# A fused attention and dynamic-convolution kernel: TensorE's order of strided convolution, attend, convolution units and kernel norm, with the orders of VectorE, ScalarE and GpSimd to match

### Which function is being tuned?

```python
def _L0_conv_ref(x, w_phi, w_theta, w_g, w_mask):          # logits, softmax, attention
    phi1 = softmax(_conv1x1(x, w_phi).reshape(b, -1), axis=1).reshape(b, c, n)
    g1 = softmax(_conv1x1(x, w_g).reshape(b, -1), axis=1).reshape(b, c, n)
    theta = _conv1x1(x, w_theta).reshape(b, c, n)
    att = einsum('bcn,bdn->bcd', g1, phi1)
    y = einsum('bcd,bdn->bcn', att, theta)
    return einsum('bihw,oi->bohw', y.reshape(b, ic, h, w), w_mask)

def _L1_conv_ref(x, w_qk, weight, temperature):            # a kernel made from the image
    qk = conv(x, w_qk, stride (3, 3), 'VALID')             # strided convolution
    q, k = split(qk, 2); q = l2norm(q); k = l2norm(k)
    attn = correlation of padded q with k at 5 x 5 shifts
    ak = conv(attn, weight, 'VALID')
    ak = ak / max(norm(ak), EPS)                           # kernel's norm
    kern = weight[None] + ak * temperature
    return relu(conv(x, kern, 3 x 3, padding 1))           # per image

x = x + _L0_conv_ref(_gn(x), ...)                          # _gn: per channel, mean and variance
x = x + _L1_conv_ref(_gn(x), ...)
return x
```

### What was edited?

TensorE's list: `strided_conv` of both runs stands ahead of `attend` instead of behind and around it, with 9 units ahead of it instead of 8 (17 in all). The turns of q and k, the apply rounds and the units between them are placed anew; `column_mean` of y stands ahead of `kernel_norms`. VectorE finishes chunks 1, 5 and 6 at other places and takes y's moments ahead of the kernel's norm. ScalarE evicts the last pair of x1 chunks ahead of the correlation. GpSimd takes y's root ahead of the kernel's.

```diff
@@ -642,23 +642,24 @@
                     pe.wait_ge(max_across, per(t, 1, 1))
                     nc.tensor.matmul(ps_max, const("ones", 1), gmx[:], start=True, stop=True
                                      ).then_inc(max_spread, 1)
-                fill(8)
+                fill(9)
                 idle(7)
-                if first:
-                    attend(t)
                 if kern:
                     if first:
                         pe.wait_ge(logit_out, per(t, CHUNKS, CHUNKS))
-                    strided_conv(k, 1 - slot, (0,))
-                if first:
+                    strided_conv(k, 1 - slot)
+                if first:
+                    attend(t)
                     pe.wait_ge(part_done, per(t, 1, 1))
                     nc.tensor.matmul(ps_den, const("ones"), part2[:], start=True, stop=True
                                      ).then_inc(den_done, 1)
                 if kern:
-                    strided_conv(k, 1 - slot, (1,))
+                    pe.wait_ge(qk_out, per(k, 2, 2))
+                    turn(k, (0, 1), range(QB))
                 if not kern:
                     pe.wait_ge(weights_in, 16)
                     idle(1)
+                fill(1)
                 if first:
 
                     pe.wait_ge(att_out, per(t, 1, 1))
@@ -666,22 +667,17 @@
                                      ).then_inc(y1_done, 1)
                 if ahead:
                     column_mean(0, x_own, t + 1, x_mean)
-                fill(2)
-                if kern:
-                    pe.wait_ge(qk_out, per(k, 2, 2))
-                    turn(k, (0, 1), range(QB))
+                if kern:
+                    pe.wait_ge(q_halo, per(k, 32, 32))
+                    pe.wait_ge(q_dup, per(k, 2, 2))
+                    turn(k, (2,), (-2, -1, QB, QB + 1))
+                fill(1)
                 if first:
                     pe.wait_ge(y1_out, per(t, 1, 1))
                     nc.tensor.matmul(ps_z, weight("theta", 64), y1_sb[:], start=True, stop=True
                                      ).then_inc(z_done, 1)
                 fill(1)
-                fill(1)
-                if kern:
-                    pe.wait_ge(q_halo, per(k, 32, 32))
-                    pe.wait_ge(q_dup, per(k, 2, 2))
-                    turn(k, (2,), (-2, -1, QB, QB + 1))
-                    fill(1)
-
+                if kern:
                     if ahead:
                         pe.wait_ge(x_vareps, per(t + 1, 1, 1))
                     pe.wait_ge(qk_sq2, per(k, 1, 1))
@@ -693,35 +689,30 @@
                 next(applied, None)
                 next(applied, None)
                 if kern:
-                    idle(3)
-                if kern and first:
-                    next(applied, None)
-                    next(applied, None)
                     fill(1)
+                next(applied, None)
+                next(applied, None)
+                if kern:
+                    idle(2)
                 if kern:
                     pe.wait_ge(k_shifted, per(k, 128, 128))
                     correlate()
-                next(applied, None)
-                if kern:
                     correlate_last()
-                next(applied, None)
-                if not first:
-                    fill(1)
+                fill(1)
+                if kern:
+                    correlate_weight(k)
+                if not kern:
+                    idle(3)
+                if first:
+                    column_mean(1, y_own, t, y_mean)
+                fill(1)
                 if kern:
                     idle(1)
-                    correlate_weight(k)
-                    fill(1)
+                    if first:
+                        pe.wait_ge(y_vareps, per(t, 1, 1))
                     kernel_norms(k)
-                    fill(1)
-                if not kern:
+                    fill(3)
                     idle(2)
-                if first:
-                    if kern:
-                        pe.wait_ge(knrm_max, per(k, 1, 1))
-                    column_mean(1, y_own, t, y_mean)
-                fill(2)
-                idle(1)
-                if kern:
                     place_kernel(k)
                 fill(CHUNKS * K)
 
@@ -928,12 +919,12 @@
                 if first:
                     dve.wait_ge(logit_out, per(t, CHUNKS, CHUNKS))
                     V.tensor_reduce(mx2[:], mx[:], AX.X, ALU.max).then_inc(max_own, 1)
-                turn_logits(0)
+                finish(1)
                 if first:
                     dve.wait_ge(max_turned, per(t, 1, 1))
                     V.tensor_reduce(gmx[:], ps_maxT.rearrange("p (j t o) -> p t j o", t=2, o=IC), AX.XY, ALU.max
                                     ).then_inc(max_across, 1)
-                finish(1)
+                turn_logits(0)
                 if first:
                     dve.wait_ge(max_spread, per(t, 1, 1))
                     V.tensor_scalar(neg_max[:], ps_max, -1.0, None, ALU.mult).then_inc(max_ready, 1)
@@ -944,10 +935,8 @@
                 turn_logits(3)
                 if ahead:
                     dve.wait_ge(x_loaded[1 - slot], slot_loads(t + 1, 1 - slot))
-                    x_stats_bn(1 - slot, range(0, 2))
+                    x_stats_bn(1 - slot, range(0, 3))
                 finish(4)
-                if ahead:
-                    x_stats_bn(1 - slot, range(2, 3))
                 if first:
 
                     dve.wait_ge(exp_done, per(t, 2 * PIECES, 2 * PIECES))
@@ -975,7 +964,6 @@
                     dve.wait_ge(z_done, per(t, 1, 1))
                     V.scalar_tensor_tensor(apply_w[:], const("fold"), std_x[slot][:], ps_z, ALU.mult, ALU.add
                                            ).then_inc(apply_ready, 1)
-                finish(5)
                 if kern:
 
                     dve.wait_ge(qk_sq, per(k, 1, 1))
@@ -998,18 +986,20 @@
 
                     y_link(x1_stats_bn(range(6, CHUNKS)))
                     own_stats(1, y_link, y_own)
-                finish(6)
+                finish(5)
+                if first:
+                    moments(1, t, y_link, y_mean, mean[1], y_vareps)
                 if kern:
                     kernel_norm(k)
-                    make_kernel(k)
-                if first:
-                    moments(1, t, y_link, y_mean, mean[1], y_vareps)
-                if kern:
-                    spread_kernel(k, 1 - slot)
                 if first:
                     dve.wait_ge(y_rstd, per(t, 1, 1))
                     V.scalar_tensor_tensor(neg_mr[:], mean[1][:], -1.0, rstd[1][:], ALU.mult, ALU.mult
                                            ).then_inc(y_neg, 1)
+                if kern:
+                    make_kernel(k)
+                finish(6)
+                if kern:
+                    spread_kernel(k, 1 - slot)
                 finish(7)
 
             run_steps(setup, step)
@@ -1120,13 +1110,13 @@
                 take_x1(0)
                 take_x1(1)
                 take_x1(2)
+                take_x1(3)
                 if kern:
                     act.wait_ge(qk_scaled, per(k, 1, 1))
                     act.wait_ge(corr_done, per(k, 1, 1))
                     A.activation(corr_sb[:], ps_corr, ACT.Copy, scale=qk_scale[:]).then_inc(corr_out, 1)
                     A.activation(corr_last_sb[:], ps_corr_last, ACT.Copy, scale=qk_scale[:]
                                  ).then_inc(corr_out, 1)
-                take_x1(3)
                 if kern:
                     square_kernel(k)
                     spread_kernel(k, 1 - slot)
@@ -1153,9 +1143,10 @@
                     inverse_root(rstd[0][:], vareps[0][:], x_vareps, t + 1, x_rstd)
                 if kern:
                     inverse_root(inv_nrm[:], nrm[:], nrm_max, t - 1, nrm_inv)
+                if first:
+                    inverse_root(rstd[1][:], vareps[1][:], y_vareps, t, y_rstd)
+                if kern:
                     inverse_root(kinv[:], knrm[:], knrm_max, t - 1, knrm_inv)
-                if first:
-                    inverse_root(rstd[1][:], vareps[1][:], y_vareps, t, y_rstd)
 
             run_steps(setup, step)
```

More of the change, by code:

```diff
@@ L703, in step @@
                     correlate()
-                next(applied, None)
+                    correlate_last()
+                fill(1)
                 if kern:
-                    correlate_last()
-                next(applied, None)
-                if not first:
-                    fill(1)
+                    correlate_weight(k)
[4 more added lines that the diff above has]
+                fill(1)
                 if kern:
                     idle(1)
-                    correlate_weight(k)
-                    fill(1)
+                    if first:
+                        pe.wait_ge(y_vareps, per(t, 1, 1))
                     kernel_norms(k)
-                    fill(1)
-                if not kern:
+                    fill(3)
                     idle(2)
-                if first:
-                    if kern:
```

(15 more changed lines are left out.)

### Where does the old version spend its time?

The page is one execution under the profiler, slowest core; times in us unless marked ns, Lnnn a source line. Parts: engine busy times, 40 slices in busy tenths (PEclk is TensorE's granted clock), DMA queues, the critical chain, the costliest instruction groups (busy, mean ns, idle before and its releaser), DMA issues.

```text
span 494.9 us, 8369 instructions
## 1 busy us (share of the span) xinstructions
PE 449.1 (91%) x3388; PEld 188.1 (38%) x3388; DVE 294.3 (59%) x713; ACT 205.3 (41%) x403; POOL 25.1 (5%) x37
## 2 busy tenths in 40 slices
PE   5896998999988999799989999899889997789995
PEld 2352343624352334334352335243533443235431
DVE  6788774389347946686638844892578045823321
ACT  1043745364445625472527443644356153512100
POOL 1000001000010001000100010000100000000000
PEclk9999997999998999999998999999989998879998
DMA  8902932656187806791497329760529050502154
GB/s 238 197 0 60 216 67 76 127 107 151 39 191 166 192 4 170 171 201 45 111 221 170 87 64 210 163 152 27 137 57 199 3 153 7 119 9 44 44 110 102
DMA packets 51858, 56.98 MB, mean 115 GB/s; under 512 B 5686, under 2 KB 42444, under 8 KB 50892
## 3 DMA queue, kind: packets, MB, share of 16 engines
q1 hardware_dynamic: 51820, 56.45, 50.7%
HBM read 17.95 MB, written 16.78 MB: 70 GB/s over the span
## 4 chain that ended last, share of the span: by engine, by line
PE 76%; DVE 13%; ACT 7%; issue 2%; POOL 1%; ACTq 0%; POOLq 0%
PE conv_ps L438 33%; PE wide L504 12%; PE mats L524 6%; PE conv_ps L625 5%; ACT x L1117 4%; PE wide L557 4%; PE wide L490 3%; DVE bn L905 3%; PE mats L541 3%; PE wide L514 2%; PE mats L530 2%; DVE band L870 2%; PE conv_ps L453 2%; DVE kern_sb L808 1%; DVE conv_w L817 1%
## 5 line engine op out<-in xcount | busy, mean ns | idle before, releaser
L438 PE MATMUL conv_ps<-band,conv_w 128*64 128x512 f32 x768 | 187.8, 622 | 2.3 <-DVE conv_w L817 1.1
L438 PEld LDWEIGHTS conv_ps<-band,conv_w 128*64 128x64 f32 x768 | 50.6, 140 | 99.7 <-issue 82.9
L750 DVE SCALAR_TENSOR_TENSOR x<-conv_ps,x 128x512 f32<-128x512 f32 x64 | 43.7, 683 | 45.4 <-PE conv_ps L438 45.0
L905 DVE BATCH_NORM_STATS2 bn<-x 128x6 f32<-128x512 f32 x64 | 40.2, 682 | 50.5 <-ACT x L1117 50.3
L504 PE MATMUL wide<-band,weight_sb 128*64 128x462 f32 (+1 forms) x192 | 61.0, 780 | 3.8 <-DVE band L870 3.8
L1101 ACT ACTIVATE raw<-raw,neg_max 128x512 f32<-128x512 f32 x64 | 45.5, 711 | 43.9 <-DVE neg_max L939 38.6
L1034 ACT ACTIVATE band<-x,neg_mr,rstd 64x4096 f32<-64x4096 f32 x15 | 57.1, 3805 | 8.2 <-DVE neg_mr L1011 5.5
L1117 ACT ACTIVATE x<-wide,mean_x 128x512 f32<-128x512 f32 x64 | 39.7, 688 | 26.1 <-PE wide L557 25.2
L857 DVE TENSOR_SCALAR_CACHE_REDUCE raw<-wide 128x512 f32<-128x512 f32 x64 | 40.3, 686 | 6.5 <-PE wide L490 6.4
L1056 ACT COPY qk<-wide 128x168 f32<-128x168 f32 (+1 forms) x48 | 10.5, 291 | 77.6 <-PE wide L504 77.6
L776 DVE BATCH_NORM_STATS2 bn<-xin 128x6 f32<-128x512 f32 x64 | 39.6, 676 | 2.6 <-DMA xin<-x 2.6
(11 more groups left out here) (103 smaller groups left out, 361.9 us busy)
## 6 DMA issues: line engine op xcount, KB each, us to landing
out<-x SPq DMA_DIRECT2D x128, 128.0 KB, 2.5
band<-band SPq DMA_DIRECT2D x29, 503.8 KB, 6.2
xin<-x SPq DMA_DIRECT2D x28, 512.0 KB, 9.1
kT<-kT SPq DMA_DIRECT2D x14, 196.0 KB
kT<-kT_ends SPq DMA_DIRECT2D x14, 196.0 KB
xin<-x SPq DMA_DIRECT2D x8, 192.0 KB, 4.2
weight_sb<-weights SPq DMA_DIRECT2D x1, 816.5 KB, 8.3
xin<-x SPq DMA_DIRECT2D x4, 128.0 KB, 5.0
```

Source lines behind the costliest of these rows:

```text
L438: mm = nc.tensor.matmul(conv_ps[64 * h:64 * h + 64, c % CONV_BANKS, :], conv_w[slot][:, h, kw, :], band[slot][h][:, PPC * c:PPC * (c + 1), ...
L750: V.scalar_tensor_tensor(y, conv_ps[:, c % CONV_BANKS, :].rearrange("p (g w) -> p g w", w=W), 0.0, y, ALU.max, ALU.add).then_inc(y_out, 1)
L905: ins = V.bn_stats(bn[1][:, n, :], x1[t % 3][:, PPC * n:PPC * (n + 1), :])
```

### How long did it take before?

| | |
|---|---|
| median of 3 runs | 498.46 us (497.98 to 501.07) |
| the profiled execution, time | 496.74 us |
| its span in the trace | 494.9 us |
| mean granted clock | 0.966 |
| TensorE matmuls (PE) busy | 449.1 us, 91% |
| VectorE (DVE) busy | 294.3 us, 59% |
| ScalarE (ACT) busy | 205.3 us, 41% |
| chain that ended last | PE 76%, DVE 13%, ACT 7%, issue 2% |
| L438, the units' matmuls | 187.8 us in 768 instructions (192 units) |
| DMA, mean | 115 GB/s |

### What was predicted before the run?

TensorE was taken to bound the kernel, so only its waits could shrink: 4.2 + 5.0 + 2.8 + 1.3 = 13.3 us, less about 2, leaving 11.5 us. Predicted 487.0 us, range 483.5 to 492.5.

### What happened to the run time?

Run time went down by 5.0%.

| | before | after |
|---|---|---|
| median | 498.22 us (4 runs, 495.47 to 501.07) | 473.12 us (4 runs, 472.44 to 475.05) |
| ratio | | 0.950, 95% interval 0.944 to 0.956 |
| profiled execution, time and span | 496.74, 494.9 us | 475.05, 473.3 us |
| TensorE matmuls busy | 449.1 us | 439.8 us |
| TensorE not busy (span less busy) | 45.8 us | 33.5 us |

The kernel is 25.1 us faster by the medians, 21.7 us by the two profiled executions (the one of after is the slowest of its four). The page of after: busy time, and the granted clock in 40 slices.

A forecast was written before the change was run, and what follows sets the result against it.

The forecast's parts named there:

- The four waits: TensorE waits at place_kernel 8.3, correlate_weight 5.0, third apply round 4.2, column_mean 2.8 us; 20.3 us together over seven steps.
- the 13.3 forecast before deductions: Sum of expected gains at TensorE's waits: 4.2 + 5.0 + 2.8 + 1.3 = 13.3 us.
- place_kernel was forecast to wait 1.0 us per step: Behind kernel_norms, place_kernel's wait shrinks only in part: 1.0 us stays per step, 7 of 8.3 us; 1.3 us gained.
- The step therefore shortens only by TensorE's own gaps.: Whole middle step: TensorE busy 48.87 of 52.04 us, work unchanged and only reordered, so only its idle gaps can shrink.
- The deduction of 2 us: About 2 us taken off for one more work switch per step and the first such step lacking units for gaps.
- the prediction's sentence that the halo copies should be ready: Attend and strided convolution only change places; exponentials and halo copies should both be ready by then; no cost given.
- The extra switch cost per step: One more switch between convolution and other work per step, counted within the deduction of about 2 us.
- The way to the other side: Unit behind correlate_last waits 2.5 us in six steps for chunk 5's finish: 15 us back, about 502 us; slower 0.03.

### Why was the prediction right in direction and less than half in size?

The measured outcome, 498.22 to 473.12 us, comes mainly from TensorE's gaps late in each of the six middle steps, which two edits together close: TensorE's idle time fell from 45.8 to 33.5 us, 2.17 us in a middle step. ScalarE evicts the last pair of x1 ahead of the correlation: with that alone put back (and the one chunk finish that would have waited for it put back as well) the kernel takes 494.06 us; the chunk finish by itself was not run. And two convolution units stand where TensorE had waited: with those two put back it takes 483.11 us. The front of TensorE's list, which is the strided convolution ahead of attend and what follows up to the norm of q and k, brings 2.7 us by itself: with it alone changed the kernel takes 495.41 us, against 498.08 us for the kernel before beside it. The kernel's norm order brings nothing once the eviction is early (473.27 us without it). The prices of single undoings, 20.9, 10.0, 5.2 (front undone, 478.34 us) and 0.2 us, add to 36 and not to 25, since the parts lean on each other. Taking y's column mean ahead of the norm costs a wait of 1.9 us per step if x1's eviction is late, and the 5.2 holds a wait of 0.5 us per step that the front undone makes itself. VectorE's other moves (chunk 1's finish, the statistics of x in one run) were never undone alone, and what they are worth stays open.

Point by point:

- **The four waits.** The prediction took 20.3 us of waits and let 7 us stay. In the profiled executions 8.3 us stay, and TensorE's whole idle time fell by 12.3 us (45.8 to 33.5), near the 13.3 forecast before deductions. place_kernel was forecast to wait 1.0 us per step and waits 0.95. This part was right.
- **"The step therefore shortens only by TensorE's own gaps."** This step failed. TensorE's busy time fell by 9.3 us (449.1 to 439.8) with the same 3388 matmuls, and the sum had no term for it. At full clock it is 0.99 us per step, 5.9 us in six. Part of it is waiting that a row counts as busy: the last two apply rounds took 2.25 us for 32 matmuls behind x1's evictions and take 1.95 with a unit ahead of them (2.25 again with the unit taken out); the second half of the logits took 1.76 and takes 1.57. The front gives another 0.34 us per step, as the kernel with the front alone changed has 48.81 us of busy time in a step against 49.15. Under 0.2 us per step is left. Of the other 3.4 us of busy time, 3.0 are the half-clock stretches of the next point.
- **The clock.** The prediction had no term for it either. In before the granted clock fell to 0.50 three times in the middle of the run, each 1.3 to 1.7 us behind place_kernel's wait, and those steps took 53.1 to 53.4 us against 52.3; after has no such stretch there. That is some 3 us of the 21.6 by which the spans differ. The page of before shows it, as three 8s among the 9s in the middle of its clock row, and a window per step shows it plainly; both were there to be read. The Trainium skill, in "TensorE: Matmul & The Clock Gate", section "Part 1: The HAM clock gate", says that the clock follows how busy TensorE has recently been. These traces agree as far as they go: falls to 0.50 in the middle of a run came in kernels with a gap of 1.3 us (before, and with the front alone changed) or of 1.8 us and more near the step's end, though not in every such step, and in none of the kernels whose longest gap there is 0.95 us.
- **The deduction of 2 us.** The first step with a kernel part did lose, 1.0 us (51.4 to 52.4), but its lack of units is the smaller reason: it left a new wait of 0.8 us for the correlation's eviction. The larger is that the prediction's sentence that the halo copies should be ready fails there. With attend no longer ahead of it, the strided convolution waited 3.0 us for them, and the q and k norm 1.8 us for the square sum (0.8 before). The extra switch cost per step can't be seen.
- **The way to the other side.** The mechanism named, a unit behind correlate_last held up by chunk 5's finish behind x1's statistics, is real. It doesn't act in the change, where those statistics end at 242.2 us and the unit starts at 243.65. With the eviction alone put back it does: up to 4.6 us per step, 28.6 us in all, and 516.26 us. It was taken too small (2.5 us), and the prediction didn't see that ScalarE's early eviction, a part of the change, keeps it away.

In sum, of 21.6 us between the spans: six steps at 3.16 us each at full clock are 19.0 (13.0 idle, 5.9 busy; five are measured, and the sixth, in the last stretch of the trace, is taken as equal), the three half-clock stretches some 3.0, the first step takes 1.0 back, and 0.6 is spread over the rest. The medians differ by 25.1 us; the other 3.4 us is the spread of single executions: the profiled one of before is 1.5 us below its median, that of after 1.9 us above.

### What carries over to other kernels?

When a step is bound by one engine and its gaps are closed, count more than the idle time: rows that run behind a wait shorten too, and a lower clock that came with the gaps can go with them. A window per step shows the lower clock before any change is made. When an operation moves down another engine's list, look at what it then stands behind: the finish of chunk 5 cost nothing or 28.6 us, depending on where a third engine evicted x1. Units of filler work belong in the wait and not beside it: two of them were worth 10 us here with no other edit.

### What did the runs show of the hardware?

Gaps far shorter than the stretch they cost go with the fall of TensorE's clock. In the kernel before, with waits of 0.84, 0.27 and 1.32 us within 7 us, it fell in three of the five steps that end between 110 and 370 us, though the waits agree to a hundredth of a microsecond in all of them. With 0.61, 0.84 and 0.95 us (the two units taken out of the gaps) it fell in none, with one gap of 1.8 us (the late eviction with chunk 5 finished early) in four of five. What decides it within one kernel stays open. The stretches last 3.1 to 3.4 us at 0.50 in the kernel before, and up to 7 us with the late eviction. In the kernel before each costs only 0.8 to 1.1 us of step time: in one of them twelve matmuls of the units took 4.44 us instead of 2.80, and the second half of the logits behind them 1.14 us instead of 1.76.
